# One scan over both blocks of a unit, three product buffers, and three PSUM banks for all matrix products

**Profile.** How to read it: one execution, slowest core, us unless ns; L and a number is a source line. 1 busy time by engine, 2 the same in 40 slices (tenths; PEclk the granted TensorE clock), 3 DMA queues, 4 the chain that set the end, 5 groups by cost and what they waited for, 6 DMA issues and landing times.

```text
span 1259.2 us, 20153 instructions
## 1 busy us (share of the span) xinstructions
PE 1067.6 (85%) x5406; PEld 798.1 (63%) x5406; DVE 1153.9 (92%) x2103; ACT 1035.5 (82%) x2223; POOL 1010.6 (80%) x626
## 2 busy tenths in 40 slices
PE   4378476488899989999999999899999999988866
PEld 3267375465666666676767676676766667666654
DVE  5986788789999899999999999999999999999995
ACT  4797398589898898889888898989889898988853
POOL 1498177668898989889898989889898898988764
PEclk8677697698999999999999999999999999999887
DMA  7476822744545454555545554555545455544545
GB/s 231 150 222 196 316 93 84 236 138 152 146 127 156 132 172 130 145 150 151 143 137 149 135 160 142 148 151 138 148 142 150 148 154 151 143 135 123 151 142 180
DMA packets 87119, 195.09 MB, mean 155 GB/s; under 512 B 11185, under 2 KB 47153, under 8 KB 86929
## 3 DMA queue, kind: packets, MB, share of 16 engines
q1 hardware_dynamic: 69008, 171.18, 41.6%
q0 software_dynamic: 17712, 22.55, 11.0%
q10 hardware_dynamic: 288, 0.07, 0.0%
HBM read 171.22 MB, written 26.48 MB: 157 GB/s over the span
## 4 chain that ended last, share of the span: by engine, by line
PE 33%; POOL 30%; issue 15%; ACT 13%; DVE 6%; DMA 2%; POOLq 0%; DVEq 0%; ACTq 0%; SPq 0%
POOL part L792 16%; PE yps L893 7%; PE bankH L1056 5%; PE bankX L1090 4%; ACT aexp L561 4%; POOL acc L854 4%; PE bankV L1080 4%; POOL tap L828 4%; PE bankG L933 3%; POOL scr L800 2%; PE bankV L933 2%; POOL x L830 2%; ACT L561 2%; DMA acc<-scr,idx 1%; ACT w L709 1%
## 5 line engine op out<-in xcount | busy, mean ns | idle before, releaser
L792 POOL TENSOR_TENSOR part<-hb,bcr 128x1024 f32<-128x1024 f32 x256 | 619.8, 2437 | 158.6 <-DVE hb L1193 125.8
L1193 DVE TENSOR_TENSOR_SCAN hb<-aexp,carry,bps 128x256 f32<-128x256 f32 x768 | 546.3, 736 | 17.5 <-ACT aexp L561 13.0
L561 ACT ACTIVATE aexp<-delta,Am 128x256 f32<-128x256 f32 x1024 | 443.3, 501 | 6.9 <-DVE hb L1193 4.1
L893 PE MATMUL yps<-idn,part 128*128 128x128 f32 x2048 | 295.3, 285 | 79.6 <-POOL part L792 63.0
L1172 DVE TENSOR_TENSOR bps<-ups,bcr 128x512 f32<-128x512 f32 x512 | 346.9, 678 | 4.5 <-DMA bcr<-brows 3.4
L893 PEld LDWEIGHTS yps<-idn,part 128*128 128x128 f32 x2048 | 247.4, 146 | 154.7 <-POOL part L792 73.7
L1193 DVE TENSOR_TENSOR_SCAN hb<-aexp,bps 128x256 f32<-128x256 f32 x256 | 167.7, 676 | 14.7 <-ACT aexp L561 13.6
L1090 PE MATMUL bankX<-w,scr 128*128 x568 | 138.7, 388 | 19.0 <-ACT scr L732 18.0
L1056 PE MATMUL bankH<-w,scr 128*128 x284 | 136.4, 603 | 3.1 <-issue 2.9
L1080 PE MATMUL bankV<-v,scr 128*128 x284 | 134.3, 595 | 2.3 <-ACT xin L614 1.9
L854 POOL DMA_INDIRECT acc<-scr,idx x71 | 114.0, 1605 | 24.1 <-DMA acc<-scr,idx 11.0
(11 more groups left out here) (181 smaller groups left out, 1621.7 us busy)
## 6 DMA issues: line engine op xcount, KB each, us to landing
bcr<-brows SPq DMA_DIRECT2D x256, 512.0 KB, 3.9
w<-in_W SPq DMA_DIRECT2D x2, 4096.0 KB, 20.5
xch<-in_x SPq DMA_DIRECT2D x16, 256.0 KB, 4.5
w<-in_x SPq DMA_DIRECT2D x4, 1024.0 KB, 9.7
xt<-scr SPq DMA_DIRECT2D x16, 256.0 KB, 2.7
acc<-scr SPq DMA_DIRECT2D x16, 256.0 KB, 2.9
v<-in_V SPq DMA_DIRECT2D x1, 4096.0 KB, 15.4
acc<-mst POOLq DMA_DIRECT2D x15, 256.0 KB
```

Source lines behind the costliest of these rows:

```text
L561: nc.scalar.activation(aexp[:, w % EXP_SLOTS, i, :], delta[:, c % 2, e, :], ACT.Exp, scale=Am[:, e, n:n + 1]).then_inc(s_a, 1)
L792: nc.gpsimd.tensor_tensor(part[:, slot:slot + 2, :, :], hb[:, state:state + 2, :, :], bcr[:, row:row + 2, CH:2 * CH].unsqueeze(2).to_broad ...
L893: mm = pe.matmul(yps[:, s, i * P:(i + 1) * P], part[:, w % (2 * PART_PAIRS), i, s * P:(s + 1) * P], idn[:, :], start=(n == 0 and s == 0 an ...
L1193: v.tensor_tensor_scan(hb[:, w % STATE_SLOTS, i, :], aexp[:, w % EXP_SLOTS, i, :], bps[w % 2][:, i, :], first, ALU.mult, ALU.add).then_inc ...
```

**Timings so far.**

| | before |
|---|---|
| median of three runs | 1264.67 us (1260.84 to 1264.9) |
| span of the profiled execution | 1259.2 us |
| granted TensorE clock, mean | 0.931 |
| busy PE / PEld | 1067.6 us (85%) / 798.1 us (63%) |
| busy DVE | 1153.9 us (92%) |
| busy ACT / POOL | 1035.5 us (82%) / 1010.6 us (80%) |

**Task.**

```python
def step(h, inp):
    d_l, b_l, c_l, x_l = inp
    h = jnp.exp(d_l[:, :, None] * A) * h + (d_l * x_l)[:, :, None] * b_l[:, None, :]
    y_l = jnp.einsum('ben,bn->be', h, c_l)
    return (h, y_l)
...
x = resid normalised
out = x + layer(x) + experts(x)
```

**Patch.** The two scans of a unit become one scan over 512 elements, the two blocks one behind the other. The decay of element 0 of each block is set to zero once at the start and never written again, so that a block begins anew at its element 0. What `carry` gave as the first value is now added to that element's product ahead of the scan (`lead`), after `head` = exp(delta of the first token times A) times `carry` was made for the 16 states of a half (`first_decays` on ScalarE, `carried_heads` on VectorE). The products get three PSUM buffers in place of two and are made two units ahead. The bank G goes: its pieces use H, V or X. All places are new.

```diff
 B_PLACES = {
-    "other": [4, 6, 7, 9, 11, 11, 13, 14, 15, 17, 17, 18, 21, 23, 23, 23, 24, 26, 27],
+    'other': [4, 6, 7, 9, 11, 11, 12, 14, 15, 17, 17, 18, 23, 24, 24, 24, 25, 26, 28],
...
 O_PLACES = {
-    "other": [3, 3, 3, 15, 19],
+    'other': [3, 3, 4, 15, 19],
...
 F_PLACES = {
-    "six": [0, 0, 5, 8, 8, 11, 11, 14, 15, 17, 17, 19, 26, 26, 28, 29, 29, 30],
+    'six': [0, 1, 5, 8, 10, 11, 12, 13, 17, 17, 18, 20, 26, 26, 29, 29, 30, 31],
...
+IN_SLOTS = 3
...
+def narrow_bank(kind, c):
+
+    if c in (1, 2):
+        return "H" if kind == "B3" else "V"
+    return "X"
...
     if kind == "B2" or kind == "O2":
-        return ["G"] if piece[1] == 0 else ["V"]
+        return ["H"] if piece[1] == 0 else ["V"]
...
     if kind == "FA":
-        return (["H"] if piece[1] < JT else []) + (["G"] if piece[1] > 0 else [])
+        return (["H"] if piece[1] < JT else []) + (["V"] if piece[1] > 0 else [])
...
-    return {"B1": ["G"], "B3": ["G"], "B5": ["G"], "O1": ["H", "V"],
-            "T1": ["H"], "T2": ["V"], "T3": ["H", "G"],
+    if kind == "B3" or kind == "B5":
+        return [narrow_bank(kind, piece[2])]
+    return {"B1": ["H"], "O1": ["H", "V"],
+            "T1": ["H"], "T2": ["V"], "T3": ["H", "X"],
...
-        bps = [ctx.enter_context(nc.psum_tensor(f"bps{i}", [P, 2, CH], F32)) for i in range(2)]
+        bps = [ctx.enter_context(nc.psum_tensor(f"bps{i}", [P, 2, CH], F32)) for i in range(IN_SLOTS)]
...
-        bank = {b: ctx.enter_context(nc.psum_tensor(f"bank{b}", [P, 512], F32)) for b in "HVXG"}
+        bank = {b: ctx.enter_context(nc.psum_tensor(f"bank{b}", [P, 512], F32)) for b in "HVX"}
...
-                at_least(act, s_scan, 2 * (w - EXP_SLOTS) + 2)
+                at_least(act, s_scan, w - EXP_SLOTS + 1)
                 for i in range(2):
                     e = 2 * q + i
-                    nc.scalar.activation(aexp[:, w % EXP_SLOTS, i, :], delta[:, c % 2, e, :], ACT.Exp,
+                    nc.scalar.activation(aexp[:, w % EXP_SLOTS, i, 1:CH], delta[:, c % 2, e, 1:CH], ACT.Exp,
                                          scale=Am[:, e, n:n + 1]).then_inc(s_a, 1)
+
+            def first_decays(w):
+
+                c, q, n = unit(w)
+                if c % CPB > 0:
+                    at_least(act, s_lead, lead_steps(w // N - 1))
+                    for i in range(2):
+                        e = 2 * q + i
+                        nc.scalar.activation(head[:, q, :, i], Am[:, e, :], ACT.Exp, scale=delta[:, c % 2, e, 0:1]).then_inc(s_a0, 1)
...
+            nc.gpsimd.memset(aexp[:, :, :, 0:1], 0.0).then_inc(rows_start, 1)
...
+            def carried_heads(w):
+
+                c, q, n = unit(w)
+                if c % CPB > 0:
+                    dve.wait_ge(s_cc, carry_copies(w - 2 * N + N - 1))
+                    dve.wait_ge(s_a0, 2 * lead_steps(w // N))
+                    v.tensor_tensor(head[:, q, :, :], head[:, q, :, :], carry[:, q, :, :], ALU.mult).then_inc(s_lead, 1)
+
+            def lead(w):
+
+                c, q, n = unit(w)
+                if c % CPB > 0:
+                    dve.wait_ge(s_lead, lead_steps(w // N))
+                    dve.wait_ge(s_b, w + 1)
+                    b = bps[w % IN_SLOTS][:, :, 0]
+                    v.tensor_tensor(b, b, head[:, q, n, :], ALU.add).then_inc(s_in, 1)
...
-            def scan(w, i):
+            def scan(w):
                 c, q, n = unit(w)
-                if i == 0:
-                    dve.wait_ge(s_b, w + 1)
-                    at_least(dve, s_part, (w - STATE_SLOTS) // 2 + 1)
-                    at_least(dve, s_cc, carry_copies(w - STATE_SLOTS))
-                    if c % CPB > 0:
-                        dve.wait_ge(s_cc, carry_copies(w - 2 * N))
-                dve.wait_ge(s_a, 2 * w + i + 1)
-                first = 0.0 if c % CPB == 0 else carry[:, q, n, i:i + 1]
-                v.tensor_tensor_scan(hb[:, w % STATE_SLOTS, i, :], aexp[:, w % EXP_SLOTS, i, :], bps[w % 2][:, i, :],
-                                     first, ALU.mult, ALU.add).then_inc(s_scan, 1)
+                dve.wait_ge(s_b, w + 1)
+                at_least(dve, s_in, led(w))
+                at_least(dve, s_part, (w - STATE_SLOTS) // 2 + 1)
+                at_least(dve, s_cc, carry_copies(w - STATE_SLOTS))
+                if w == 0:
+                    dve.wait_ge(rows_start, 1)
+                dve.wait_ge(s_a, 2 * w + 2)
+                v.tensor_tensor_scan(hb[:, w % STATE_SLOTS].rearrange("p i t -> p (i t)"), aexp[:, w % EXP_SLOTS].rearrange("p i t -> p (i t)"),
+                                     bps[w % IN_SLOTS][:, :, :].rearrange("p i t -> p (i t)"), 0.0, ALU.mult, ALU.add).then_inc(s_scan, 1)
...
                 if w % 2 == 1 and w >= 3:
                     keep_carry(w - 3)
-                scan(w, 0)
-                if (w + 1) % N == 0 and w + 1 < UNITS:
-                    scale_by_delta(w + 1)
-                if w + 1 < UNITS:
-                    products(w + 1)
-                scan(w, 1)
+                scan(w)
                 for piece in at[w]:
                     do(piece)
+                if (w + 2) % N == 0 and w + 2 < UNITS:
+                    scale_by_delta(w + 2)
+                    carried_heads(w + 2)
+                if w + 1 < UNITS:
+                    lead(w + 1)
+                if w + 2 < UNITS:
+                    products(w + 2)
```

More of the change, by code:

```diff
@@ L65 @@
 O_PLACES = {
-    1: [1, 3, 4, 12, 19],
-    14: [3, 3, 4, 10, 20],
-    15: [0, 0, 5, 6, 11],
-    "other": [3, 3, 3, 15, 19],
+    1: [1, 1, 4, 6, 18],
+    14: [3, 3, 5, 19, 23],
+    15: [0, 5, 7, 8, 16],
+    'other': [3, 3, 4, 15, 19],
 }
 F_PLACES = {
[3 rows of a table removed]
-    "five": [0, 7, 8, 11, 13, 15, 16, 16, 17, 19, 20, 28, 29, 29, 31],
-    "six": [0, 0, 5, 8, 8, 11, 11, 14, 15, 17, 17, 19, 26, 26, 28, 29, 29, 30],
-    15: [17, 21, 29, 29, 31],
[3 rows of a table added]
+    'five': [0, 7, 9, 10, 13, 14, 14, 16, 19, 19, 20, 28, 28, 29, 31],
+    'six': [0, 1, 5, 8, 10, 11, 12, 13, 17, 17, 18, 20, 26, 26, 29, 29, 30, 31],
+    15: [23, 23, 27, 29, 30],
 }
@@ L80 @@
 RA_PLACES = {
-    "router": [8, 8, 8, 8, 8, 8],
+    'router': [8, 8, 8, 8, 9, 9],
 }
 ST_PLACE = 1
-LAST_GATE = (16, 24)
-LAST_HALVES = (22, 25, 28)
+LAST_GATE = (17, 29)
+LAST_HALVES = (21, 27, 31)
 DVE_CONV = (0,)
@@ L153, in carry_copies, with lead_steps, led @@
     return sum(carried(2 * k // (2 * N)) for k in range(w // 2 + 1)) if w >= 0 else 0
+def lead_steps(r):
+    return sum(k // 2 % CPB > 0 for k in range(r + 1))
+def led(w):
+    return sum(k // (2 * N) % CPB > 0 for k in range(w + 1))
 LATER = {
[5 rows of a table removed]
[5 rows of a table added]
 }
@@ L208, in count_uses @@
     order = list(prologue())
-    for c in range(CHUNKS):
-        for place in pieces(c):
-            order += place
+    for place in places_of("PE"):
+        order += place
     order += epilogue()
-    uses, count = {}, {"H": 0, "V": 0, "X": 0, "G": 0}
+    uses, count = {}, {"H": 0, "V": 0, "X": 0}
     for piece in order:
@@ L275, in mamba_moe @@
         idx = sb("idx", [P, JT], I32)
-        whole = sb("whole", [P, TOPK * TT], I32)
         te = sb("te", [1, JT], I32)
+        whole = idx[:, 0:TOPK * TT]
         xch = sb("xch", [P, SUB, D])
@@ L289, in mamba_moe @@
         carry = sb("carry", [P, 2, N, 2])
+        head = sb("head", [P, 2, N, 2])
         aexp = sb("aexp", [P, EXP_SLOTS, 2, CH])
@@ L338, in mamba_moe @@
         zero_set = sem("zero_set")
+        rows_start = sem("rows_start")
         xt_zero = sem("xt_zero")
@@ L344, in mamba_moe @@
         sact = sem("sact")
-        full = {b: sem("full_" + b) for b in "HVXG"}
-        free = {b: sem("free_" + b) for b in "HVXG"}
+        full = {b: sem("full_" + b) for b in "HVX"}
+        free = {b: sem("free_" + b) for b in "HVX"}
         z_done = sem("z_done")
@@ L374, in mamba_moe @@
         s_cc = sem("s_cc")
+        s_a0 = sem("s_a0")
+        s_lead = sem("s_lead")
+        s_in = sem("s_in")
         s_part = sem("s_part")
@@ L421, in wait_x2_read @@
         def wait_x2_read(eng, c):
-            wait_full(eng, "G", ("B5", 0, c - 2))
+            wait_full(eng, narrow_bank("B5", c - 2), ("B5", 0, c - 2))
             eng.wait_ge(xps, 2 * (c - 1))
@@ L442, in load_chunk @@
                 if c >= 1:
-                    wait_full(sp, "G", ("B1", 0, c - 1))
+                    wait_full(sp, "H", ("B1", 0, c - 1))
                 sp.dma_start(xch[:, :, :], x_rows[c * CH:(c + 1) * CH, :].rearrange("(s p) d -> p s d", p=P)).then_inc(ld_xch[c % 2], 16)
@@ L461, in do @@
                     c = piece[2]
-                    wait_taken(sp, "G", piece)
+                    wait_taken(sp, narrow_bank("B5", c), piece)
                     for k in range(2):
@@ L469, in do @@
                     c = piece[2]
-                    for s, b in enumerate("HG"):
+                    for s, b in enumerate("HX"):
                         t = SUB * c + s
@@ L503, in do @@
```

(91 more changed lines are left out.)

**After the run.** Slower: a run takes 2.6% more time than it did.

| | before | after |
|---|---|---|
| median | 1263.68 us (1260.84 to 1264.9, 4 runs) | 1296.45 us (1293.7 to 1298.88, 4 runs) |
| span of the profiled execution | 1259.2 us | 1291.9 us |
| busy DVE | 1153.9 us | 1129.5 us |
| span less busy DVE | 105.3 us | 162.4 us |
| busy PE / ACT / POOL | 1067.6 / 1035.5 / 1010.6 us | 1074.8 / 1046.6 / 1011.1 us |

The kernel became slower: the ratio is 1.0262, with a 95% interval of 1.024 to 1.0285. VectorE has 24 us less to do and stands still 57 us longer.

What follows compares the result with a forecast made beforehand. VectorE was taken to bound the kernel; its work falls 738 - 686 = 52 us, counted as 45, of which 30 to 35 come through: 1264.7 - 33 = 1232 us, range 1212 to 1258.

Steps and rivals of the forecast that it cites:

- VectorE bounds the kernel, so less work there gains time.: Where the change acts, VectorE was taken as the limit, busy 97.3 and 98.6 us of 100 in two stretches.
- A 512-element scan takes 1.21 us, the two-element sum 0.16 us.: Durations on VectorE: 676 ns + 256 x 2.1 ns for the long scan; the sum a little under a 193 ns product.
- VectorE loses 45 us of work.: VectorE's scans, sums and head products: 738 - 686 = 52 us less, counted as 45 because old records overlap by 24.
- the 24 products of the heads: Small products added on VectorE, estimated at 5 us in all.
- Of the 45 us, 30 to 35 shorten the kernel.: Whole kernel: 30 to 35 us of VectorE's 45 us saving was let through, giving 1264.7 - 33 = 1232 us.
- V shared by the turned expert tiles and their second product: On TensorE: with three banks it can stand at a bank ScalarE hasn't emptied, and the sums behind it wait.
- The strongest way to the other side: Bank waits hold TensorE, GpSimd, state slots and VectorE: some 4 us in each of 14 chunks beyond the gain, 1276 us.
- The 27 us that VectorE waits for exponentials stay or grow.: Ahead of VectorE's scans: the 27 us of waiting for exponentials may stay or grow.
- GpSimd's wait for the scans shrinks.: On GpSimd: its longest wait, 125.8 us for the scans, shrinks with them.

**Why the prediction was wrong.**

Main cause: one PSUM bank was taken from the matrix products, and the turned expert tiles (transposed by TensorE) went into V, the bank of the second expert product. With three banks, but the old two scans and the old places, the kernel took 1330.71 us, 68 us more than the kernel before. With nothing but the turned expert tiles put into V it took 1319.27 us, 58 us more: TensorE then waited 48.8 us in all, ahead of the second product, for ScalarE to copy the turned tile out, and VectorE 62.9 us for that product, in place of 5.4. With all other pieces moved off the fourth bank and the turned tiles left there it took 1278.34 us, 17 us more. The new places take back part of it: with three banks and the new places, but the old two scans, the kernel took 1290.61 us, 28 us more than the kernel before on the same chip, of the 33 us that the whole change lost. So the loss is there without the merged scan.

Point by point:

- *VectorE bounds the kernel, so less work there gains time.* True of the kernel before, with 1.4 us idle in 100 in the best stretch; not of the kernel with three banks. There an expert tile's second product on TensorE, the multiplication by it on VectorE, the turning of the result on TensorE, its copy by ScalarE and the next tile's second product follow each other through one bank, and VectorE waits in its turn. Merging the scans on top of three banks took 27 us of work off VectorE (1156.7 to 1129.4 us busy) and the time went from 1330.71 to 1333.99 us; the idle time grew by 30 us. On the new places it was the same: 28 us less work (1157.6 to 1129.5), and the ratio to the kernel before went from 1.023 to 1.0262, within the intervals.
- *A 512-element scan takes 1.21 us, the two-element sum 0.16 us.* Right: 1.207 and 0.150 us.
- *VectorE loses 45 us of work.* It lost 24 (1153.9 to 1129.5). The 45 were 52 us by count times mean duration, less 7 for overlap, with no reason for the 7; but the old scans' records overlap by 24 us, and 52 less 24 leaves 28. The distances of starts on the timelines say where the work went. In a unit with a carried value (384 of them) 0.10 us was saved: two such units took 3.82 us before and 3.62 after. In a unit of the chunks that begin a sequence (128) it was 0.05: there the old scans had begun 0.59 us apart, with the ends of their records overlapping, and a unit took 703.35 - 701.59 = 1.76 us before and 706.01 - 704.30 = 1.71 after, where count times mean said 0.14 us less. And the 24 products of the heads cost 20.9 us in place of 5. By these, an estimate is 38.4 + 6.4 - 20.9 = 23.9 us.
- *Of the 45 us, 30 to 35 shorten the kernel.* This is the step that failed, and the size of one term with it. The prediction named the wait (V shared by the turned expert tiles and their second product, TensorE standing at a bank that ScalarE hasn't emptied) but let it take only 10 to 15 us of the gain. It measured 58 us by itself on the old places, and three banks with the new places and the old scans lost 28 us. Of the work taken off VectorE nothing came through.
- *The strongest way to the other side: bank waits hold TensorE, then GpSimd's products, then the six state slots and VectorE, 1276 us.* The direction and the path through TensorE came, and GpSimd's wait for TensorE's sums grew from 31.2 to 53.6 us; the time was 20 us longer. The end of that path was another: GpSimd and the state slots didn't hold VectorE, whose 5.5 us of waiting for GpSimd ahead of its scans were gone. The waits that grew were for the tanh of an expert tile (15.2 to 37.3 us), for `ups` (3.7 to 23.5), for the second expert product (5.4 to 19.3) and for the gate's products (3.7 to 22.8).
- *The 27 us that VectorE waits for exponentials stay or grow.* They fell to 14.2 us.
- *GpSimd's wait for the scans shrinks.* Hardly: 125.8 to 118.7 us.

What stays open: the merged scan alone, with four banks, took 1282.47 us, but with two product buffers, where a product must wait for the scan just ahead of it (3.97 us for two units with a carried value in place of 3.82; 704.79 - 702.84 = 1.95 in place of 1.76 for one without). Four banks with three buffers weren't run, so what the merged scan would gain without the bank's loss isn't known. Nor were the new places run with four banks: that the 28 us are the banks' alone isn't shown. The waits say that the loss there is of another make: with three banks and two scans, the new places cut VectorE's wait for the second expert product from 61.9 to 14.0 us, but its waits for tanh, gate and `ups` grew from 28.2 to 59.3 us together. Why those grew wasn't tested.

**What to carry to other kernels.**

Before a PSUM bank is taken from one use for another, follow each piece that moves: which product comes next into the bank it moves to, who empties that bank, and what stands ahead of the emptying in that engine's own order. With the turned expert tiles alone moved, the emptying took 0.58 us, but in one tile followed on the timeline it began 1.16 us after the tile was there, and 48 of 71 products waited for it. An engine that is 97% busy is the limit only as long as its inputs arrive in time; work taken off it at the price of a longer wait elsewhere comes back as idle time, as the 27 us of work did here. And the worth of merging instructions is read from the distance of their starts on the timeline, not from count times mean duration.

**What the runs showed of the hardware.**

A VectorE product of 32 elements with both inputs in SBUF took 0.18 to 1.93 us (24 of them, mean 0.871 us). All but the first of those that took over 0.2 us ended within 0.07 us of the end of a GpSimd instruction that was under way when they began. The timelines of the two engines after the change:

```profile
347.95 2.36 POOL L829 TENSOR_TENSOR part<-hb,bcr 128x1024 f32<-128x1024 f32 x1
```

```profile
348.42 1.93 DVE L1212 TENSOR_TENSOR head<-head,carry 128x32 f32<-128x32 f32 x1
350.28 0.15 DVE L1221 TENSOR_TENSOR bps<-bps,head 128x2 f32<-128x2 f32 x1
```

GpSimd's product ends at 350.31, the small product at 350.35. The sum behind it, which has one input in SBUF and one in PSUM, took 0.150 us in the mean of 384. The Trainium skill, "SBUF — State Buffer", section "Who interferes with whom", states that a VectorE instruction with two SBUF inputs contends with a GpSimd instruction that reads SBUF, that the port pair which they share is an exclusive lock, and that issue order decides who blocks. This trace agrees: the product that began behind GpSimd's took 1.93 us, and one that ran with no GpSimd instruction under way took 0.18.

Records of VectorE overlap where the next instruction has nothing to wait for. In the kernel after, behind the scan of 1.20 us that starts at 766.22, the sum starts at 767.34, 0.08 us before the scan's record ends. With the merged scan and only two product buffers, where the product had to wait for the scan's buffer, it started 0.21 us behind the sum in place of 0.05.
